# Recurrent layers of a fused transformer kernel: steps of one half of the batches between the products of the other

## The chip, the cores and the metric

The kernel runs on one core of a Trainium2 chip. The metric is the device time of one execution in microseconds (us), the median of several runs. Five engines work from queues of their own, each in the order in which its program was written, and meet only at semaphores: TensorE (PE in the profile, with PEld for its weight loads), VectorE (DVE), ScalarE (ACT), GpSimd (POOL), and SyncE (SP), which here issues the DMAs.

## The reference, cut to what matters

Four layers follow each other: a latent attention block, two recurrent layers of the RWKV kind, and a block with two cross attentions and an MLP. The change concerns the two recurrent layers, which differ in their weights alone. B = 4 batches, T = 256 tokens, E = 256 channels in h = 32 heads of s_ = 8.

```python
xa = _ln(x, ln1_w, ln1_b)
sx = concat([state[:, 1:2] - xa[:, :1], xa[:, :-1] - xa[:, 1:]], axis=1)
xxx = einsum('blfd,fde->blfe', tanh((xa + sx * maa_x) @ maa_w1).reshape(b, l, 5, DM), maa_w2)
xm = xa[:, :, None] + sx[:, :, None] * (maa_stack + xxx)
xk, xw, xv, xr, xg = (xm[:, :, j] for j in range(5))
w = exp(-exp(time_decay + tanh(xw @ td_w1) @ td_w2)).reshape(b, l, h, s_)
r, k, v = xr @ Wr.T, xk @ Wk.T, xv @ Wv.T          # each (b, l, h, s_)
g = silu(xg @ Wg.T)
def step(s, rkvw):
    r_t, k_t, v_t, w_t = rkvw
    a = k_t[..., :, None] * v_t[..., None, :]
    out = einsum('bhi,bhij->bhj', r_t, u * a + s)
    s = a + w_t[..., :, None] * s
    return (s, out)
og = groupnorm(scan(step, s0, rkvw)) * gn_w + gn_b
x1 = x + og * g @ Wo.T
xc = _ln(x1, ln2_w, ln2_b);  sx2 = shift(xc)
kk = square(relu((xc + sx2 * ffn_maa_k) @ Wfk.T));  rr = sigmoid((xc + sx2 * ffn_maa_r) @ Wfr.T)
return x1 + rr * (kk @ Wfv.T)
```

## The kernel before

`X` holds the 1024 tokens (N = B * T) by token in 8 tiles of 128. A recurrent layer keeps its channels on the partitions, as 2 channel tiles (`CT`) of 128, with all 1024 tokens along a row. PSUM has 8 banks of 512 float32 columns, so each product of a layer fills two banks for each channel tile, one for each 512 tokens. `rwkv(r)` (r = 0, 1) is written once for each engine, and the whole layer goes through its stages one after the other:

- **Stages ahead of the steps** (TensorE lines 709 to 775). The layer norm with its transposes (L530), the shift (L1138, L1142), the token mix `Z` (L717, tanh at L1463), then five rounds: a low-rank product `lora` (L735), a mix on VectorE (L1166, L1170), and the products by the weights (L746), which ScalarE takes out of PSUM (L1469 to L1489) into the keys `KC`, values `VC`, receptances `RC`, decays `WE` and gates `GC`. Then the bonus `BON` (L1174, L774, L1184) and the values split into a high and a low part (`VS`, L1487, L1180).
- **16 steps**, one for each channel tile and each of the 8 columns j of a head's state. `spread(it)` (L787) repeats value column j over its head by two float32r products into PSUM; VectorE multiplies by the keys into `AE` (L1190) after copying the start state in (L1188), and runs the recurrence over all tokens as one scan into `SE` (L1198); GpSimd multiplies by the receptances into `RS` (L1741); TensorE adds the head's sum into the output bank (L805). The spread of step it + 2 is issued ahead of the sum of step it. `AE`, `SE` and `RS` have two buffers each.
- **Stages behind the steps**: the group norm (L1492 to L1500, L814, L1202, L1204), the output product (L827) added into `X` (L1209), the second norm and shift, and the channel mix (L838, L848, L855, L1221, L1223). Two pieces of preparation for the cross attention lie in between: `prep_keys` (L688, 32 products with one column) and `prep_values` (L697), whose weights SP reloads (`PREP`).

Each engine's program is in this order, with nothing of the next stage or layer ahead of it:

```python
for it, (ct, j) in enumerate(steps):
    if it + 2 < len(steps):
        spread(it + 2)
    ...
    pe.wait_ge(r_rs, 16 * r + it + 1)
    for half in range(2):
        last = mm(PS[:, 2 * ct + half, :], RED[:, j, :], RS[it % 2][:, half * HALF:(half + 1) * HALF], ...)
    last.then_inc(r_red, 1)
```

Of the kernel before, what the change touches and what calls it, by code (L numbers as in the profile page):

```python
# [16 lines left out]
P = 128  # L17
# [58 lines left out]
MIX_ORDER = [FW, FK, FV, FR, FG]  # L76

# [46 lines left out]
def build(nc, d, out, stop=9):  # L124
# [66 lines left out]
    def cv(name, k=0):  # L191
# [48 lines left out]

    c1 = Carve()
    XA = c1(CT * B * TX, "p (c b t) -> p c b t", c=CT, b=B)
    WE = c1(CT * B * TX, "p (c b t) -> p c b t", c=CT, b=B)
    at_sx = c1.at
    SX = c1(CT * N, "p (c n) -> p c n", c=CT)
    XX = c1(CT * N, "p (c n) -> p c n", c=CT)
    Z = c1(2 * N, "p (k n) -> p k n", k=2)
    at_x5 = c1.at
    X5 = [c1(CT * N, "p (c n) -> p c n", c=CT) for _ in range(2)]

    VS = [nc.alloc_sbuf_tensor_at(name, [P, CT * N], F32R, offset=arena_at + 4 * at)[:, :].rearrange("p (c n) -> p c n", c=CT)
          for name, at in (("r_v_high", at_sx), ("r_v_low", at_x5 + CT * N))]
    KC = c1(CT * N, "p (c n) -> p c n", c=CT)
    VC = c1(CT * N, "p (c n) -> p c n", c=CT)
    RC = c1(CT * N, "p (c n) -> p c n", c=CT)
    GC = c1(CT * N, "p (c n) -> p c n", c=CT)
    DL = XX[0:DD, 0, :]
    AE = [c1(B * TX, "p (b t) -> p b t", b=B) for _ in range(2)]
    SE = [c1(B * TX, "p (b t) -> p b t", b=B) for _ in range(2)]
    RS = [XX[:, k, :] for k in range(2)]  # L260
    BON = c1(CT * N, "p (c n) -> p c n", c=CT)
    XH1 = XX.rearrange("p c n -> p (c n)").rearrange("p (i e) -> p i e", i=NT)
    CEN, SQ = X5[0], X5[1]
    GRS = Z
    Y = XX
    RELU, KK, RR = KC, VC, RC.rearrange("p c n -> p (c n)").rearrange("p (i e) -> p i e", i=NT)
    GT = GC.rearrange("p c n -> p (c n)").rearrange("p (i e) -> p i e", i=NT)
    RWB = c1(NRW)
    RW = [RWA[:, :], RWB]

# [68 lines left out]
    r_xx, r_z, r_zt, r_lora, r_tmp, r_x5 = (sem(f"r_{x}") for x in ("xx", "z", "ztanh", "lora", "mixtmp", "mixed"))  # L339
    r_unit, r_uev, r_rku, r_bon, r_bn = (sem(f"r_{x}") for x in ("unit", "unit_ev", "rku", "bonus", "bonus_v"))  # L340
    r_rep, r_ae, r_se, r_rs, r_red, r_o = (sem(f"r_{x}") for x in ("rep", "k_by_v", "state", "rstate", "red", "outs"))
    r_sq, r_var, r_rstd, r_y, r_wo, r_x1 = (sem(f"r_{x}") for x in ("sq", "var", "rstd", "y", "wo", "x1"))
    r_xkr, r_kk, r_kk2, r_rr, r_rrd, r_kv, r_x2 = (sem(f"r_{x}") for x in ("xkr", "kk", "kk2", "rr", "rrd", "ffn_v", "x2"))
    r_we0, r_sel, r_vh, r_vl = sem("r_we0"), sem("r_spread_sel"), sem("r_v_high"), sem("r_v_low")
# [64 lines left out]
    with block:  # L409
# [3 lines left out]
        def _(sp):  # L413
# [46 lines left out]
            if stop >= 3:  # L460
# [11 lines left out]
                sp.wait_ge(r_x2, 2 * NT)  # L472
# [37 lines left out]
            done = {1: m_x, 2: r_x2, 3: m_x}[min(stop, 3)]  # L510
            base = {1: 0, 2: NT, 3: NT}[min(stop, 3)]
            for i in range(NT):
                sp.wait_ge(done, base + i + 1)
                sp.dma_start(out[i * P:(i + 1) * P, :], X[:, i, :]).then_inc(stored, 16)
# [4 lines left out]
        def _(pe):  # L519
# [161 lines left out]
            def prep_keys(a):  # L681

                pe.wait_ge(ld_prep, 32 * a + 16)
                pe.wait_ge(a_dv, a + 1)
                for h in range(H3):
                    bias_k = CV[:, CAT[f"bias_k{a + 1}"] + h:CAT[f"bias_k{a + 1}"] + h + 1]
                    for ct in range(CT):
                        mm(PS[:, 3, ct * H3 + h:ct * H3 + h + 1], PREP[:, h, ct * P:(ct + 1) * P], bias_k, start=True, stop=True)  # L688
                mm(PS[0:32, 3, CT * H3:(CT + 1) * H3], ONES32[:, :], QK[a], start=True, stop=True).then_inc(a_gp, 1)

            def prep_values(a):

                pe.wait_ge(ld_prep, 32 * a + 32)
                pe.wait_ge(ld_bo, 16 * (a + 1))
                DVH = DV[a].rearrange("p (h k) -> p h k", k=17)
                for h in range(H3):
                    mm(PS[0:17, 7, 0:E], DVH[:, h, :], PREP[:, h, :], start=h == 0, stop=False)  # L697
                mm(PS[0:17, 7, 0:E], LAST17, BO[a], start=False, stop=True).then_inc(a_bvp, 1)

            def rwkv(r):  # L700
                def w(name, pattern=None, **s):
                    at, n = RW_COLS[name]
                    a = RW[r][:, at:at + n]
                    return a.rearrange(pattern, **s) if pattern else a

                def big(name):
                    return w(name, "p (c n) -> p c n", c=CT)

                norm_transposes(1 + 2 * r, XH1)
                pe.wait_ge(ld_rw[r], 16)  # L710

                pe.wait_ge(r_xx, 2 * r + 2)
                W1 = big("w1")
                for k, (lo, hi) in enumerate(((0, 128), (128, 160))):
                    for half in range(2):
                        for ct in range(CT):
# [21 lines left out]
                def product(lhsTs, rhss, rows=P):  # L738
# [3 lines left out]
                    if u >= 2:  # L742
                        pe.wait_ge(r_uev, 11 * r + u - 1)
# [1171 lines left out]
```

## Time and profile before

| | us |
|---|---|
| median of 3 runs | 2077.03 |
| lowest and highest of them | 2075.44, 2081.76 |
| the profiled execution | 2079.2 |
| its span, first to last instruction | 2077.4 |
| VectorE busy in the span | 1383.1 (67%) |
| TensorE busy in the span | 1863.5 (90%) |
| mean granted TensorE clock | 0.954 |

The profile is of one execution. The profiled execution's 2079.2 us are its span and 1.8 us around it. Busy shares are averages over four layers with different limits, so the rows below are read stage by stage. A matmul of float32 values appears as two records, one of float32r as one; the end of a matmul record is modelled, so the distance between starts is its price. A granted clock of 1.00 is 2.4 GHz, one of 0.50 is 1.2 GHz.

### The profile page before, as it was taken

To read this page: it belongs to the slowest core of one execution; us is meant where nothing else is said; L and a number is where in the kernel's file an instruction comes from. 1 tells how busy PE (TensorE), PEld (TensorE's weight loads), DVE (VectorE), ACT (ScalarE), POOL (GpSimd) and SP (SyncE) were. 2 spreads that over 40 slices of the span, in tenths; PEclk is the share of its full clock that TensorE was granted. 3 is DMA by queue.
4 is the path that set the end of the run, shared out by engine and by line. 5 is a ranking of instruction groups with operands and counts; after the bars stand their busy time and mean duration, and the time that the engine had idled before them with its cause. 6 is when DMAs were issued, how large, how long until landed. Compare 5 with 4: busy or idle time off the path is not lost.

```text
span 2077.4 us, 30579 instructions
## 1 busy us (share of the span) xinstructions
PE 1863.5 (90%) x10184; PEld 1410.3 (68%) x10184; DVE 1383.1 (67%) x2930; ACT 917.8 (44%) x1963; POOL 516.2 (25%) x912
## 2 busy tenths in 40 slices
PE   7888898978697967699999999996999999999979
PEld 4545455633364435488889888885888898888856
DVE  6566574047945495557888888875578778787740
ACT  2444454221032302345555555553455555555531
POOL 3000001001400041123443434422243433434210
PEclk9999999999978997789999999998999999999979
DMA  3000002020020001200000000000000000000010
GB/s 134 16 1 16 1 1 101 1 101 0 0 81 0 0 0 41 72 9 14 21 13 15 20 13 20 8 16 18 9 14 22 20 8 20 13 20 10 1 41 21
DMA packets 18503, 48.38 MB, mean 23 GB/s; under 512 B 2292, under 2 KB 8823, under 8 KB 16631
## 3 DMA queue, kind: packets, MB, share of 16 engines
q1 hardware_dynamic: 18424, 47.33, 6.9%
q8 instruction: 49, 0.80, 0.2%
q14 instruction: 30, 0.25, 0.0%
HBM read 46.21 MB, written 1.05 MB: 23 GB/s over the span
## 4 chain that ended last, share of the span: by engine, by line
PE 51%; DVE 6%; issue 3%; ACT 2%; POOL 0%; DVEq 0%; ACTq 0%
PE psum L870 40%; PE psum L907 5%; PE psum L543 1%; PE psum L551 1%; ACT arena L1549 1%; DVE a_probs_low L1323 1%; DVE small L1272 1%; PE psum L530 1%; PE psum L688 1%; PE psum L827 0%; PE psum L971 0%; DVE arena L1043 0%; DVE x_by_token L1297 0%; PE psum L697 0%; PE psum L848 0%
## 5 line engine op out<-in xcount | busy, mean ns | idle before, releaser
L1644 POOL TENSOR_TENSOR arena<-arena,small 128x32 f32<-128x32 f32 x256 | 61.6, 241 | 704.1 <-DVE small L1284 704.1
L1549 ACT ACTIVATE arena<-psum,small 128x512 f32<-128x512 f32 x256 | 175.8, 687 | 134.3 <-DVE small L1278 130.9
L870 PE MATMUL psum<-a_probs_high,a_values_high 128*128 128x256 f32 x512 | 147.7, 289 | 36.0 <-issue 21.2
L1272 DVE TENSOR_REDUCE small<-psum 128x1 f32<-128x512 f32 x256 | 174.4, 681 | 3.7 <-PE psum L870 3.7
L1323 DVE TENSOR_TENSOR a_probs_low<-psum,a_probs_high 128x512 fp32r<-128x512 f32 x256 | 176.1, 688 | 1.0 <-ACT a_probs_high L1573 0.9
L1645 POOL TENSOR_SCALAR arena<-arena,small 128x480 f32<-128x480 f32 x256 | 171.6, 670 | 0.0
L1540 ACT ACTIVATE a_keys_high<-psum,arena 128x512 fp32r<-128x512 f32 x128 | 88.1, 688 | 162.4 <-PE psum L870 162.4
L907 PE MATMUL psum<-selections,arena 128*128 128x128 f32 x1024 | 154.8, 274 | 0.0
L1573 ACT ACTIVATE a_probs_high<-psum 128x512 fp32r<-128x512 f32 x256 | 151.9, 594 | 2.4 <-PE psum L907 0.7
L870 PE MATMUL psum<-a_value_weights_high,ctx_high 128*128 128x256 f32 x512 | 145.0, 283 | 0.4 <-DVE a_queries_low L1253 0.3
L870 PE MATMUL psum<-a_probs_low,a_values_high 128*128 128x256 f32 x512 | 144.3, 282 | 0.0
L870 PE MATMUL psum<-a_probs_high,a_values_low 128*128 128x256 f32 x512 | 144.3, 282 | 0.0
L870 PE MATMUL psum<-a_value_weights_high,ctx_low 128*128 128x256 f32 x512 | 143.4, 280 | 0.0
L870 PE MATMUL psum<-a_value_weights_low,ctx_high 128*128 128x256 f32 x512 | 142.9, 279 | 0.0
L1741 POOL TENSOR_TENSOR arena<-arena 128x1024 f32<-128x1024 f32 x32 | 70.0, 2187 | 290.4 <-DVE arena L1198 290.4
L1434 ACT ACTIVATE arena<-psum 128x512 f32<-128x512 f32 x192 | 112.8, 597 | 65.2 <-PE psum L637 62.8
L1538 ACT ACTIVATE a_values_high<-psum 128x512 fp32r<-128x512 f32 x128 | 76.6, 598 | 135.5 <-PE psum L870 135.5
L907 PEld LDWEIGHTS psum<-selections,arena 128*128 128x128 f32 x1024 | 123.1, 141 | 13.4 <-issue 0.4
L870 PEld LDWEIGHTS psum<-a_probs_high,a_values_high 128*128 128x128 f32 x512 | 96.5, 189 | 47.7 <-issue 45.2
L1253 DVE SCALAR_TENSOR_TENSOR a_keys_low<-psum,arena,a_keys_high 128x512 fp32r<-128x512 f32 x128 | 95.9, 749 | 46.8 <-ACT a_keys_high L1540 46.5
L870 PE MATMUL psum<-ctx_high,a_weights_high 128*128 128x512 f32 x256 | 102.8, 402 | 11.1 <-DVE a_rows_low L1242 11.1
L870 PE MATMUL psum<-a_keys_high,a_queries_high 128*128 128x512 f32 x256 | 110.1, 430 | 2.1 <-ACT arena L1549 1.3
(241 smaller groups left out, 4916.3 us busy)
## 6 DMA issues: line engine op xcount, KB each, us to landing
arena<-in_wp SPq DMA_DIRECT2D x32, 257.0 KB, 2.6
arena<-in_w SPq DMA_DIRECT2D x4, 1024.0 KB, 6.0
ctx_by_channel<-in_wqt SPq DMA_DIRECT2D x2, 2048.0 KB, 11.6
ctx_by_channel<-in_wof SPq DMA_DIRECT2D x2, 2048.0 KB, 8.1
arena<-in_wo SPq DMA_DIRECT2D x32, 128.0 KB, 2.0
arena<-in_wv SPq DMA_DIRECT2D x16, 256.0 KB, 2.7
rwkv_weights<-in_rw SPq DMA_DIRECT2D x1, 3040.0 KB, 9.8
arena<-in_rw SPq DMA_DIRECT2D x1, 3040.0 KB, 10.0
```

What stands on the lines that cost most here:

```text
L870: ins = mm(out, x[u], y[v], start=k == 0 and j == 0, stop=k == len(lhsTs) - 1 and j == len(PARTS) - 1)
L907: ins = pe.transpose(PS[:, T_BANKS[n % 2], k * P:(k + 1) * P], P3[:, n % 4, k * P:(k + 1) * P], IDENT)
L1253: ins = dve.scalar_tensor_tensor(dst, bank, WB[p][:, WHICH[what]:WHICH[what] + 1], high.bitcast(F32), ALU.add, ALU.subtract)
L1272: dve.tensor_reduce(small(0, n, p), PS[:, n % 2, :], AX.X, ALU.max).then_inc(a_mx, 1)
L1323: dve.tensor_tensor(PT3[n // 2 % 2][1][:, :, cols], PS[:, T_BANKS[n % 2], :].rearrange("p (k n) -> p k n", k=KT3), PT3[n // 2 % 2][0][:, : ...
L1434: A(PT0[c % 4][:, r, :], PS[:, 4 + t % 2, :], ACT.Exp, scale=1.0 / D0).then_inc(p_exp, 1)
L1538: ins = A(dst, bank.rearrange("p (k n) -> p k n", k=2), ACT.Copy)
L1540: ins = A(dst, bank, ACT.Identity, bias=WB[p][:, WHICH[what]:WHICH[what] + 1])
L1549: A(P3[:, n % 4, :], PS[:, n % 2, :], ACT.Exp, bias=small(1, n, p), scale=SCALE3, accum_out=small(2, n, p)).then_inc(a_exp, 1)
L1573: A(PT3[n // 2 % 2][0][:, :, (n % 2) * P:(n % 2 + 1) * P], PS[:, T_BANKS[n % 2], :].rearrange("p (k n) -> p k n", k=KT3), ACT.Copy).then_i ...
L1645: pool.tensor_scalar(row[:, LEAD:], row[:, LEAD:], rec, 1.0, ALU.mult, ALU.mult).then_inc(a_p, 1)
L1741: pool.tensor_tensor(RS[it % 2].rearrange("p (b t) -> p b t", b=B), SE[it % 2][:, :, 0:T], RC[:, ct, :].rearrange("p (b t) -> p b t", b=B) ...
```

## The change

The four batches are cut into two halves of two batches (512 tokens). Every buffer of a layer (`XA`, `WE`, `SX`, `KC`, `SE` and the rest) exists once for each half, in a class `Half` with half the columns; half h owns PSUM banks 4h to 4h + 3, and every product of a half fills one bank for each channel tile. The semaphores are doubled likewise. A table `PLACES`, made by `places()`, gives one order for all engines: first the stages ahead of the steps for half 0 of layer 0, then four phases, then the stages behind the steps for half 1 of layer 1. In a phase the 16 steps of one half have two places each, an even one (spread, copy and multiplication into `AE`) and an odd one (scan, product by the receptances); between the places stand the stages of the other half, evenly spread: 16 groups in the first phase, 37 in the second (behind the steps of layer 0, half 0, then ahead of them in layer 1), 29 in the third, 21 in the fourth. `prep_keys` and `prep_values` are cut into four parts each. The sum of step it - 1 is issued at the odd place of step it, so that TensorE asks for a product by the receptances one step later than it was made.

Names of the parts: n1a, n1b, n1c (first norm), shift1, z, lora0 to lora4, mix0 to mix4, prod0 to prod4, bon1 to bon3 (bonus, value split) ahead of the steps; g0, g1, g2 (group norm), pk (`prep_keys`), wo, x1, n2a to n2c, pv (`prep_values`), shift0, fk, fr, fv, x2 behind them.

```diff
+HB = B // 2
+HN, HT = HB * T, NT // 2
+STEPS = CT * S8
+def places():
+    out = [(None, x) for x in before_steps(0, 0)]
+    phases = [((0, 0), before_steps(0, 1)), ((0, 1), after_steps(0, 0) + before_steps(1, 0)),
+              ((1, 0), after_steps(0, 1) + before_steps(1, 1)), ((1, 1), after_steps(1, 0))]
+    for (r, h), groups in phases:
+        for k in range(2 * STEPS):
+            lo, hi = (len(groups) * x // (2 * STEPS) for x in (k, k + 1))
+            out.append(((r, h, k), [y for x in groups[lo:hi] for y in x]))
+        out.append(((r, h, 2 * STEPS), []))
+    return out + [(None, x) for x in after_steps(1, 1)]
...
-                for it, (ct, j) in enumerate(steps):
-                    if it + 2 < len(steps):
-                        spread(it + 2)
...
+            def rwkv_step(r, h, place):
+                it, odd = divmod(place, 2)
+                if place == 0:
+                    rwkv_spread(r, h, 0)
+                    rwkv_spread(r, h, 1)
+                if not odd and 1 <= it < STEPS - 1:
+                    rwkv_spread(r, h, it + 1)
+                if odd and it > 0:
+                    rwkv_reduce(r, h, it - 1)
+                if it == STEPS:
+                    rwkv_reduce(r, h, it - 1)
...
+            def rwkv():
+                for step, parts in PLACES:
+                    if step:
+                        rwkv_step(*step)
+                    for part in parts:
+                        rwkv_part(*part)
...
+                if not odd:
+                    chain.link(dve.tensor_copy(AE[:, :, 0], S0[:, ct, j, H.batches]))
+                    dve.wait_ge(r_rep[h], STEPS * r + it + 1)
+                    dve.tensor_tensor(AE[:, :, 1:TX], by_batch(half_bank(h, 2 + it % 2)), by_batch(H.KC[:, ct, :]), ALU.mult).then_inc(r_ae[h], 1)
+                    return
...
+                dve.wait_ge(r_ae[h], STEPS * r + it + 1)
+                if it >= 2:
+                    dve.wait_ge(r_rs[h], STEPS * r + it - 1)
+                dve.tensor_tensor_scan(SE.rearrange("p b t -> p (b t)"), H.WE[:, ct, :, :].rearrange("p b t -> p (b t)"),
+                                       AE.rearrange("p b t -> p (b t)"), 0.0, ALU.mult, ALU.add).then_inc(r_se[h], 1)
```

**VectorE, the last rows ahead of the first step of layer 0.** Before, the bonus and value split of all tokens and then the steps without a break:

```order
L1174 SCALAR_TENSOR_TENSOR arena<-arena,channel_vectors 128x1024 x2
L1180 TENSOR_TENSOR r_v_low<-arena,r_v_high 128x1024 x2
L1184 TENSOR_TENSOR arena<-psum,arena 128x1024 x2
L1188 COPY arena<-start_states 128x4
L1190 TENSOR_TENSOR arena<-psum,arena 128x4x256
L1198 SCALAR_TENSOR_TENSOR arena<-arena 128x1028
```

Now, in the first phase, two steps of half 0 (L1215 copy, L1217 multiplication, L1225 scan) with a mix of half 1 (L1274, L1279) behind the second scan:

```order
L1215 COPY arena<-start_states 128x2
L1217 TENSOR_TENSOR arena<-psum,arena 128x2x256
L1225 SCALAR_TENSOR_TENSOR arena<-arena 128x514
L1274 SCALAR_TENSOR_TENSOR arena<-psum,channel_vectors,arena 128x512 x2
L1279 TENSOR_TENSOR arena<-arena 128x512 x2
```

The mixes stood ahead of all steps; they now stand between the scans of the other half, and each operation has half the columns.

**TensorE, in the middle of the steps of layer 0.** Before, the sum of one step and the spread two steps on, alone:

```order
L805 MATMUL psum<-arena,selections 128x512 x2
L787 MATMUL psum<-r_v_high,spread 128x512
L787 MATMUL psum<-r_v_low,spread 128x512
L787 MATMUL psum<-r_v_high,spread 128x512
L787 MATMUL psum<-r_v_low,spread 128x512
L805 MATMUL psum<-arena,selections 128x512 x2
```

Now (L838 spread, L848 and L850 the sum, L793 a lora and L803 products of the other half):

```order
L850 MATMUL psum<-arena,selections 128x512
L793 MATMUL psum<-arena,rwkv_weights 128x512 x2
L803 MATMUL psum<-arena,rwkv_weights 128x512 x6
L838 MATMUL psum<-r_v_high_59,spread 128x512
L838 MATMUL psum<-r_v_low_60,spread 128x512
L848 MATMUL psum<-arena,selections 128x512
```

Eight products of the other half stand between a sum and the next spread.

**TensorE, behind the last step of layer 0.** Before, the mean products (L814), `prep_keys` in one piece and the output product:

```order
L814 MATMUL psum<-arena,selections 128x512 x4
L688 MATMUL psum<-channel_vectors,ctx_by_channel 128x1 x32
L689 MATMUL psum<-bias_key_bq,ones 32x16
L827 MATMUL psum<-rwkv_weights,arena 128x256 x16
```

Now, in the second phase (L740 and L742 `prep_keys`, L894 the output product of half 0, L838 and L850 steps of half 1):

```order
L740 MATMUL psum<-channel_vectors,ctx_by_channel 128x1 x8
L850 MATMUL psum<-arena,selections 128x512
L740 MATMUL psum<-channel_vectors,ctx_by_channel 128x1 x8
L742 MATMUL psum<-bias_key_bq,ones 32x16
L838 MATMUL psum<-r_v_high_61,spread 128x512
L838 MATMUL psum<-r_v_low_62,spread 128x512
L894 MATMUL psum<-rwkv_weights,arena 128x256 x8
```

The preparation and the output product are now spread over the steps of the other half.

## Rows read from the trace of the kernel before

**Rows 1.** Busy time by stretch: stages ahead of, in and behind the steps of layer 0.
```profile
core 0: us, PE busy (x) PEld busy (x) DVE busy (x) ACT busy (x) POOL busy (x), PEclk, DMA share, GB/s
413.00:498.50 85.50, 74.34 (x181) 32.70 (x179) 43.26 (x55) 23.60 (x26) 1.13 (x3) 0.94 0.15 61
498.50:567.30 68.80, 46.33 (x125) 22.24 (x124) 67.37 (x46) 1.94 (x2) 32.83 (x15) 0.99 0.00 0
567.30:638.00 70.70, 62.50 (x241) 43.62 (x240) 30.61 (x69) 23.43 (x31) 2.31 (x3) 0.81 0.17 60
```
**Rows 2.** Timeline of VectorE (start, us, line): last write ahead, first step, last write.
```profile
415.65 0.42 DVE L1052 TENSOR_TENSOR x_by_token<-psum,ctx_by_channel 128x256 f32<-128x256 f32 x1 [2.70 <-PE psum L551]
...
497.17 0.16 DVE L1188 COPY arena<-start_states 128x4 f32<-128x4 f32 x1
...
862.60 0.42 DVE L1223 TENSOR_TENSOR x_by_token<-arena,x_by_token 128x256 f32<-128x256 f32 x1
```
**Rows 3.** Timeline of VectorE: the first scan, and a step in the middle.
```profile
498.56 2.30 DVE L1198 TENSOR_TENSOR_SCAN arena<-arena 128x1028 f32<-128x1028 f32 x1
...
509.73 1.21 DVE L1190 TENSOR_TENSOR arena<-psum,arena 128x1024 f32<-128x1024 f32 x1
511.03 3.15 DVE L1198 TENSOR_TENSOR_SCAN arena<-arena 128x1028 f32<-128x1028 f32 x1
514.10 0.14 DVE L1188 COPY arena<-start_states 128x4 f32<-128x4 f32 x1
```
**Rows 4.** Timeline of POOL: a product by the receptances, and a smaller one.
```profile
509.84 2.19 POOL L1741 TENSOR_TENSOR arena<-arena 128x1024 f32<-128x1024 f32 x1 [2.23 <-DVE arena L1198]
...
866.93 0.72 POOL L1613 TENSOR_TENSOR a_weights_low<-arena,a_weights_high 128x256 fp32r<-128x256 f32 x1
```
**Rows 5.** Timeline of PE: transposes, products, a sum, two spreads, preparations, last products.
```profile
419.31 3.84 PE L530 MATMUL psum<-selections,arena 128*128 128x128 f32 x16 [3.69 <-DVE arena L1043]
...
453.84 10.66 PE L746 MATMUL psum<-arena,rwkv_weights 128*128 128x512 f32 x24
...
512.08 1.98 PE L805 MATMUL psum<-arena,selections 128*128 128x512 f32 x4 [1.52 <-POOL arena L1741]
...
514.13 0.39 PE L787 MATMUL psum<-r_v_low,spread 128*128 128x512 f32 x1
514.36 0.40 PE L787 MATMUL psum<-r_v_high,spread 128*128 128x512 f32 x1
...
577.11 11.14 PE L688 MATMUL psum<-channel_vectors,ctx_by_channel 128*128 128x1 f32 x64
...
605.24 8.01 PE L697 MATMUL psum<-ctx_by_channel,bias_value_less 128*17 128x256 f32 x32
...
628.31 7.07 PE L855 MATMUL psum<-rwkv_weights,arena 128*128 128x256 f32 x32
```
**Rows 6.** Timeline of VectorE: operations of 512 and 256 columns, and two last products.
```profile
600.84 2.67 DVE L1043 TENSOR_SCALAR arena<-x_by_token,mean_var,token_rstd 128x256 f32<-128x256 f32 x8
...
634.74 0.41 DVE L1221 TENSOR_TENSOR arena<-psum,arena 128x256 f32<-128x256 f32 x1
...
635.86 0.41 DVE L1221 TENSOR_TENSOR arena<-psum,arena 128x256 f32<-128x256 f32 x1
...
880.65 2.48 DVE L1242 TENSOR_TENSOR a_rows_low<-arena,a_rows_high 128x512 fp32r<-128x512 f32 x4
...
890.19 0.75 DVE L1253 SCALAR_TENSOR_TENSOR a_keys_low<-psum,arena,a_keys_high 128x512 fp32r<-128x512 f32 x1 [0.65 <-ACT a_keys_high L1540]
```
**Rows 7.** Timeline of ACT: half a row out of PSUM, and a table load.
```profile
432.93 0.60 ACT L1463 ACTIVATE arena<-psum 128x512 f32<-128x512 f32 x1 [7.67 <-PE psum L717]
...
575.26 1.28 ACT L1497 ACT_TABLE_LOAD   x1
```
**Rows 8.** Busy time in stretches of 4 us, as rows 1 (granted clock third from the right).
```profile
429.00:433.00 4.00, 3.86 (x5) 1.82 (x6) 0.00 (x0) 0.07 (x1) 0.00 (x0) 0.50 0.19 82
...
576.00:580.00 4.00, 4.00 (x29) 3.28 (x29) 0.00 (x0) 3.96 (x5) 0.00 (x0) 0.98 0.00 0
580.00:584.00 4.00, 4.00 (x20) 4.00 (x21) 2.89 (x3) 1.99 (x2) 0.00 (x0) 0.50 0.02 4
```

More of the change, by code:

```diff
@@ L76, with before_steps, after_steps @@
 MIX_ORDER = [FW, FK, FV, FR, FG]
+HB = B // 2
+HN, HT = HB * T, NT // 2
+STEPS = CT * S8
+PK_PARTS = 4
+def before_steps(r, h):
+    names = ["we n1a", "n1b", "n1c", "shift1", "z lora0", "mix0", "lora1 prod0", "mix1", "lora2 prod1", "mix2", "lora3 prod2",
+             "mix3", "lora4 prod3", "mix4 bon1", "prod4 bon2", "bon3"]
+    return [[(n, r, h) for n in x.split()] for x in names]
+def after_steps(r, h):
+    names = ["g0", "g1"] + ([f"pk{k}" for k in range(PK_PARTS)] if h == 0 else []) + ["g2", "wo", "x1", "n2a", "n2b", "n2c"]
+    names += ([f"pv{k}" for k in range(PK_PARTS)] if h == 0 else []) + ["shift0", "fk", "fr", "fv", "x2"]
+    return [[(n, r, h) for n in x.split()] for x in names]
+def places():
[8 more added lines that the diff above has]
+    return out + [(None, x) for x in after_steps(1, 1)]
+PLACES = places()
 H3, D3 = 16, 128
@@ L470, in _ @@
                 sp.dma_start(CTXT, d["ctxT"]).then_inc(ld_ctx, 16)
[L472 removed]
+                for h in range(2):
+                    sp.wait_ge(r_x[h], 2 * NT)
                 for a in range(2):
@@ L679, in perceiver, with prep_keys @@
                 mlp(0, 0, XN0, W1_0, W2_0, HID0)
[L681 to L685, printed above, removed]
+            def prep_keys(a, part):
+                if part == 0:
+                    pe.wait_ge(ld_prep, 32 * a + 16)
+                    pe.wait_ge(a_dv, a + 1)
+                    pe.wait_ge(r_sq[0], CT * a + CT)
+                for h in range(H3 // PK_PARTS * part, H3 // PK_PARTS * (part + 1)):
@@ new lines, in rwkv_z @@
+            def rwkv_z(r, h):
+                H, W1 = HALVES[h], by_tile(r, "w1")
+                if h == 0:
+                    pe.wait_ge(ld_rw[r], 16)
+                pe.wait_ge(r_shift[h], 6 * r + 2)
+                for k, (lo, hi) in enumerate(((0, 128), (128, 160))):
+                    for ct in range(CT):
+                        last = mm(half_bank(h, k)[0:hi - lo, :], W1[:, ct, lo:hi], H.XX[:, ct, :], start=ct == 0, stop=ct == CT - 1)
+                    last.then_inc(r_z[h], 1)
@@ new lines, in half_sums, with rwkv @@
+            def half_sums(h, done, count, term):
+                for i in range(HT + 1):
+                    if i < HT:
+                        term(i).then_inc(done, 1)
+                    if i > 0:
+                        dve.wait_ge(done, count + i)
+                        chain.link(dve.bn_stats(STAT[:, HT * h + i - 1, :], X[:, HT * h + i - 1, :]))
+            def rwkv():
+                for step, parts in PLACES:
+                    if step:
+                        rwkv_step(*step)
+                    for part in parts:
+                        rwkv_part(*part)
@@ L1229, in cross @@
+            def cross(a):
+                if a:
+                    dve.wait_ge(a_x, NT)
+                else:
+                    for h in range(2):
+                        dve.wait_ge(r_x[h], 2 * NT)
                 n = chain.link(dve.memset(PBA[:, :, H3:17], 1.0))
-                norm(5 + a, X, XH3, False)
+                norm(1 + a, X, XH3, False)
                 if a == 0:
@@ L1518, in cross, with rwkv @@
+            def rwkv():
+                for _, parts in PLACES:
+                    for part in parts:
+                        rwkv_part(*part)
             def cross(a):
@@ L1670, in cross @@
                 if a == 0:
-                    pool.wait_ge(r_x2, 2 * NT)
+                    for h in range(2):
+                        pool.wait_ge(r_x[h], 2 * NT)
                 else:
```

712 lines of the change are left out of this document (376 added, 336 removed).

## The prediction

> **What bounds the kernel now.** I read the busy time by stretch first, to see which engine is full where. In the recurrent layers no engine is full throughout: ahead of the steps of layer 0 TensorE is busy 74.3 of 85.5 us and VectorE 43.3; in the steps VectorE is busy 67.4 of 68.8 us and TensorE 46.3; behind them TensorE has 62.5 of 70.7 us and VectorE 30.6 [rows 1]. Layer 1 repeats this. The stages are a chain through three engines, so each stage pays for its own engine while another stands idle; the reader is to see in rows 1 that the bound changes from PE to DVE and back. The timeline gives the length: from the end of the last write ahead of the layers (415.65 + 0.42 = 416.07) to the end of the last write of layer 1 (862.60 + 0.42 = 863.02) there are **446.95 us** [rows 2]. Work outside is unchanged, so I price this stretch alone.
>
> **Prices at half the columns.** A matmul's work does not change: two halves of 512 columns are what one product of 1024 was. A 512-column float32 product costs 10.66 / 12 = 0.89 us (24 records, two each), one of 256 columns 7.07 / 16 = 0.44, a transpose 3.84 / 16 = 0.24, a spread 0.23 a record, a sum after a wait 1.98 / 2 = 0.99 [rows 5]. So for a half, **ahead of the steps** TensorE has 36 products and 8 transposes (z 4, loras 10, prod0 2, prod1 6, prod2 to prod4 12, bonus 2): 33.9 us. **In the steps**: 16 x (0.46 + 0.99) + 2 centring products: 25.0. **Behind them**: 18 products' worth and 8 transposes: 17.9. `prep_keys` ran 11.14 us, but 0.98 granted clock shows 29 records in 4 us and 0.50 shows 20 [rows 8], each 4 us with little else, so at full clock about 0.11 a record, 7.4 us in all (bounds 7.0 and 11.4); `prep_values` took 8.01 [rows 5], 7.6 with its last product at full clock.
>
> VectorE: a tensor_tensor of 512 columns is 2.48 / 4 = 0.62, with a scalar too 0.75 busy, of which I take 0.70 from start to start; a norm tile is 2.67 / 8 = 0.33; an added tile of x2 is 635.86 - 634.74 = 1.12 [rows 6]. Ahead: norm 2.4 with its small operations, shift 2.6, five mixes of 2.6, bonus and split 3.9: 22.1. Behind: g2 2.8, x1 3.9, norm 2.4, shift 4.0, x2 4.9: 18.0.
>
> A **half step** on VectorE has no row. Before, a step is 4.37 us from multiplication to next copy [rows 3]. The first scan, with POOL idle, took 2.30; the one at 511.03 took 3.15, and POOL's product from 509.84 to 512.03 lay over its first 1.00 us [rows 3, 4]. So POOL held the scan up by 0.85 us. A half scan is 1.15, copy and multiplication 0.82. POOL's half product lies between 0.72 (256 columns) and 2.19 (1024) [rows 4]; on the line, 1.2. It starts with the end of a scan, so some 0.4 us of it lie over the next scan. A half step is then 2.35, between 1.97 (nothing in the way) and 3.1 (all of POOL's product in the way). Twice that is 4.70 for 4.42: halving costs about 0.3 x 32 = 9 us of VectorE.
>
> The Trainium skill (SBUF — State Buffer, Who interferes with whom) says that a VectorE instruction with two SBUF inputs and a GpSimd instruction that reads SBUF share a read port, and that the second to start is blocked until the first ends. The trace agrees to 0.15 us (0.85 of 1.00). By the rule alone the half step would be 2.45, and the whole 6 us longer.
>
> **The four phases.** In each, one half's steps and the other's stages share the queues. Sums, VectorE / TensorE: phase one 37.6 + 22.1 = 59.7 / 25.0 + 33.9 = 58.9; phase two 37.6 + 18.0 + 22.1 = 77.7 / 25.0 + 17.9 + 15.0 + 33.9 = 91.8; phase three 77.7 / 76.8; phase four 55.6 / 57.9. With only the greater of each: 59.7 + 91.8 + 77.7 + 57.9 = 287. But the queues hand work to each other, and each is in order: a part that waits holds the step behind it. I walked each phase place by place with these prices and let every part start when its engine and its input were free:
> - Phase one, 65: VectorE waits 0.6 for the first spread, 1.6 at mix0 (z, tanh and lora0 are 6 us, two steps 4.7), 0.8 for a spread behind prod2, 0.9 for the receptances, 1.4 for the bonus.
> - Phase two, 100: TensorE is the bound and waits itself, 2.5 for the norm's rows, 1.3 in fr for a table load of 1.28 and the sigmoid [rows 7], 2.8 for shift1, 0.6 for a tanh of 0.60 [rows 7]; VectorE ends 1 to 2 after it.
> - Phase three, 90: VectorE waits 4.6 for fv, 3.1 for lora0, 2.6 and 2.4 for lora3 and lora4 behind prod1 and prod2, 1.7 and 2.3 at the bonus, less what its own later work takes back.
> - Phase four, 63: TensorE's preparation and fv hold the last steps.
>
> Sum 318, **and 5 for some 100 hand-overs at 0.05**. **First half of layer 0, alone:** before, 416.07 to 497.17 is 81.1 for all tokens; half is 40.5, and table loads, small operations and z at half clock (0.50 [rows 8]) do not halve: 46 (40 to 50). **Last half of layer 1, alone:** 70.7 [rows 1] less the two preparations is 51.6; half is 26, the four table loads around it, the norm's small operations and the clock, which fell to 0.50 where TensorE had stood idle or had one-column products [rows 8], stay: 37 (28 to 42). Altogether 46 + 323 + 37 = 406 against 447: **41 us less**.
>
> Costed at nothing: ScalarE's table loads double, 14 more of 1.28 [rows 7], but it is busy 23.6, 1.9 and 23.4 us in the three stretches [rows 1], and most loads lie ahead of a wait; without that cover, 18 us. SP's reload between the two preparations had 605.24 - 588.25 = 17 us [rows 5] and has about 10 in my walk: 0 to 7 us if late. The queue of POOL gets only the two memsets besides its products. The second read of the sums (one step on) costs VectorE nothing, since the scan needs POOL's product of two steps before.
>
> 2079.2 - 41 = **2038** for the profiled execution, whose time is 2 us above the median of 2077.0. About 0.3% (6 us) is what a measurement of this kernel can tell from no change.
>
> **Rivals.**
> 1. **Fuller overlap.** The waits of the walk fall into slack that I did not see, and each phase costs the greater sum: 46 + 287 + 37 = 370, 77 less, 2002. For it: spreads run a step ahead, `AE`, `SE` and `RS` are doubled. Against: phases one and three have nearly equal sums on both engines, where any order mismatch shows. 0.15.
> 2. **The port.** Parts behind a scan may not cover POOL's product but be blocked by it, so that all of it stands in VectorE's way: 0.8 more for each of 64 half steps, 51, of which phase two (14 us of slack on VectorE) hides 13: 38 more, 2076. It decides from 0.55 us more a step (35 / 64), where the gain falls to 0.3%. For it: 0.85 us of 1.00 lost now [rows 3, 4]. Against: a mix begins with operations that read PSUM. 0.12. The skill's rule above allows the other way round too: a VectorE part that starts first keeps POOL out, and the sums come late.
> 3. **Queues in the way (slower).** A multiplication on VectorE waits for its spread, and the spread stands behind the other half's products on TensorE (lora2 and prod1 are 8 x 0.89 = 7.1 us, VectorE's lead is three places, 3.5 us). If the stages then run as in series, the stretch is 46 + 37 + 3 x 45 + 3 x 36 + 30 (preparations) + 64 x 2.35 = 506, 59 more, 2138. It decides where less than 59 of the 273 us of stages in the phases are covered. For it: TensorE waited 1.5 us for POOL in every step [rows 5]. Against: the walk has that wait a step later, and the lead is short only behind prod1. 0.10.
>
> **How the numbers follow.** The forecast's own case (2020 to 2060) has 0.55, the rivals 0.15, 0.12 and 0.10; 0.08 is for prices a little worse than mine, 2060 to 2072. The range 2004 to 2072 leaves out the slower case and half of the fullest overlap. Faster by over 0.3%: 0.55 + 0.15 + 0.08 and a third of the port case, 0.82; within it 0.08; slower 0.10.
>
> **What would show it.** Right: the first scan of the changed kernel some 46 us after the layers begin; four phases of 65, 100, 90 and 63 us; half scans of 1.2 to 1.6 us; TensorE above 0.95 of the clock in the phases; VectorE's waits in them for TensorE at mix0, bonus and fv. Wrong: a half step above 2.7 us (the port), VectorE waiting on TensorE at most steps (rival 3), or hardly ever (rival 1); a first or last part far from 46 and 37.

## The result and the profile after

| | before | changed |
|---|---|---|
| median (us) | 2079.5, 6 runs (2075.4 to 2081.8) | 2064.1, 6 runs (2060.9 to 2069.1) |
| ratio | | 0.993, interval 0.991 to 0.995 |
| span of the profiled execution | 2077.4 | 2064.6 |
| stretch of the recurrent layers in it | 446.95 | 431.2 |
| mean granted TensorE clock, whole span | 0.954 | 0.956 |

The change gains 15 us; 41 were forecast. The stretch holds it: 15.8 us less. The rest of the program, which the change does not touch, took between 1629 and 1640 us in the thirteen executions profiled here (span less stretch: 1630.5 before, 1633.4 changed), so from here on stretches are compared, not whole times. Each is of one execution, but parts that an edit leaves alone repeat closely: phase one is 66.0 us in the changed kernel and in experiments 1, 5 and 6.

VectorE's timeline of the changed kernel gives the ends of the stretch and of its first part: last write ahead, first step of half 0, last write of layer 1, as [rows 2].

```profile
414.29 0.42 DVE L1125 TENSOR_TENSOR x_by_token<-psum,ctx_by_channel 128x256 f32<-128x256 f32 x1 [2.69 <-PE psum L601]
...
461.52 0.16 DVE L1215 COPY arena<-start_states 128x2 f32<-128x2 f32 x1
...
845.45 0.42 DVE L1315 TENSOR_TENSOR x_by_token<-arena,x_by_token 128x256 f32<-128x256 f32 x1
```

The windows view, cut at the first step of each phase and behind the last write of x2 in phase four, gives six parts: head, phases one to four, tail (columns as [rows 1]; the granted clock is third from the right).

```profile
414.71:461.52 46.81, 37.55 (x80) 14.21 (x80) 23.30 (x45) 15.60 (x23) 1.12 (x3) 0.89 0.27 111
461.52:527.51 65.99, 59.42 (x148) 26.08 (x148) 57.12 (x91) 15.40 (x25) 19.29 (x18) 0.97 0.00 0
527.51:637.56 110.05, 98.75 (x316) 53.35 (x316) 72.91 (x133) 32.44 (x51) 18.97 (x18) 0.92 0.11 39
637.56:735.34 97.78, 81.61 (x216) 40.74 (x216) 72.23 (x133) 30.10 (x46) 19.33 (x18) 0.93 0.00 1
735.34:804.45 69.11, 63.51 (x236) 39.55 (x237) 50.11 (x90) 15.78 (x26) 18.94 (x16) 0.90 0.17 61
804.45:845.87 41.42, 23.40 (x69) 14.37 (x67) 16.65 (x44) 14.15 (x21) 0.00 (x0) 0.79 0.00 0
```

The forecast was 46, 65, 100, 90, 63 and 37, and 5 for hand-overs. Head and phase one came out, 2 us over; phases two to four and the tail are 28 over. With the 5 for hand-overs set against it the stretch is 25 longer than forecast (431.2 for 406). The windows show where: in phases two to four TensorE is busy 98.8, 81.6 and 63.5 us, and its work was priced at 91.8, 76.8 and 57.9. That is 17 us of busy time without one product more, and the clock stands at 0.90 to 0.93 where the forecast wanted above 0.95.

TensorE's timeline shows the same instructions at two prices: the first and last piece of `prep_keys` in phase two, the output product behind it, z in phase two, fk in phase three and in the tail.

```profile
530.86 1.84 PE L740 MATMUL psum<-channel_vectors,ctx_by_channel 128*128 128x1 f32 x16
...
540.85 3.41 PE L740 MATMUL psum<-channel_vectors,ctx_by_channel 128*128 128x1 f32 x16
...
545.43 4.81 PE L894 MATMUL psum<-rwkv_weights,arena 128*128 128x256 f32 x16
...
595.06 5.44 PE L780 MATMUL psum<-arena 128*128 128x512 f32 x8 [2.41 <-DVE arena L1238]
...
665.55 6.25 PE L901 MATMUL psum<-arena,rwkv_weights 128*128 128x512 f32 x8 [2.20 <-DVE arena L1238]
...
828.96 6.46 PE L901 MATMUL psum<-arena 128*128 128x512 f32 x8 [5.21 <-DVE arena L1238]
```

z and fk have 4 products of 0.89, 3.6 us; they take 5.4 to 6.5. Windows of 4 us show the clock in the key products, in z and in fk:

```profile
539.00:543.00 4.00, 4.00 (x14) 2.97 (x15) 2.43 (x3) 0.00 (x0) 1.10 (x1) 0.50 0.00 0
...
595.00:599.00 4.00, 3.94 (x5) 1.09 (x6) 1.81 (x2) 0.60 (x1) 1.09 (x1) 0.58 0.00 0
...
667.00:671.00 4.00, 4.00 (x6) 1.54 (x5) 2.71 (x5) 0.60 (x1) 2.27 (x2) 0.54 0.00 0
```

It falls to 1.2 GHz at two kinds of place: within the one-column products, where TensorE is busy without a break, and where it stood idle or half idle just before. VectorE's waits (engine, line, what it waited for, us in total, times, longest) are the rest of the overrun's candidates: at spreads (L1217), at x2 for fv (L1313) and at the mixes for lora (L1274).

```profile
DVE arena L1217 <- PE psum L838: 26.0, 18, 4.4
DVE arena L1313 <- PE psum L922: 17.1, 3, 6.1
DVE arena L1274 <- PE psum L793: 16.9, 7, 5.4
DVE x_by_token L1306 <- PE psum L894: 10.4, 6, 5.9
```

### The profile page after: what moved, and what is told of

Its sections match the earlier page's. It is cut to its first block, busy times and chain, and to the rows that moved or that the text cites. A ratio compares the mean times of both kernels' runs of the same rounds, so it can differ in the third digit from the quotient of the medians.

```text
span 2064.6 us, 30981 instructions
## 1 busy us (share of the span) xinstructions
PE 1865.2 (90%) x10184; PEld 1408.4 (68%) x10184; DVE 1395.0 (68%) x3122; ACT 944.7 (46%) x2035; POOL 522.9 (25%) x948
## 4 chain that ended last, share of the span: by engine, by line
PE 55%; DVE 6%; issue 3%; ACT 3%; POOL 0%; DVEq 0%; ACTq 0%; POOLq 0%
PE psum L944 40%; PE psum L981 5%; PE psum L601 1%; PE psum L593 1%; PE psum L850 1%; ACT arena L1678 1%; PE psum L803 1%; DVE a_probs_low L1434 1%; DVE small L1383 1%; PE psum L901 1%; PE psum L1068 1%; PE psum L1045 1%; PE psum L894 0%; DVE x_by_token L1408 0%; PE psum L740 0%
## 5 line engine op out<-in xcount | busy, mean ns | idle before, releaser
L1863 POOL TENSOR_TENSOR arena<-arena 128x512 f32<-128x512 f32 x64 | 76.3, 1192 | 308.4 <-DVE arena L1225 287.1
L981 PEld LDWEIGHTS psum<-selections,arena 128*128 128x128 f32 x1024 | 123.1, 141 | 13.0
L1401 DVE TENSOR_TENSOR a_heads_low<-psum,a_heads_high 128x256 fp32r<-128x256 f32 x128 | 54.4, 425 | 86.4 <-ACT a_heads_high L1683 86.4
```

What stands on the lines that cost most here:

```text
L981: ins = pe.transpose(PS[:, T_BANKS[n % 2], k * P:(k + 1) * P], P3[:, n % 4, k * P:(k + 1) * P], IDENT)
L1863: pool.tensor_tensor(by_batch(H.RS[it % 2]), H.SE[it % 2][:, :, 0:T], by_batch(H.RC[:, ct, :]), ALU.mult).then_inc(r_rs[h], 1)
```

## The experiments

Theory C: the walk was right at full clock, and TensorE's lower clock inside the phases and the tail is what it left out. Theory Q: parts that wait in the in-order queues hold the phases up, and the clock falls only where there is slack. Theory P: POOL's product blocks VectorE. All lengths below are of the stretch in the profiled execution, in the order head, phases one to four, tail.

**1. Key products 112 columns wide** (changed kernel; the constants' columns are put in another order, so that 112 lie behind each).

```diff
-                for h in range(H3 // PK_PARTS * part, H3 // PK_PARTS * (part + 1)):
-                    bias_k = CV[:, CAT[f"bias_k{a + 1}"] + h:CAT[f"bias_k{a + 1}"] + h + 1]
-                    for ct in range(CT):
-                        mm(PS[:, 1, ct * H3 + h:ct * H3 + h + 1], PREP[:, h, ct * P:(ct + 1) * P], bias_k, start=True, stop=True)
+                for n in range(CT * H3 // PK_PARTS * part, CT * H3 // PK_PARTS * (part + 1)):
+                    ct, h = divmod(n, H3)
+                    bias_k = CV[:, CAT[f"bias_k{a + 1}"] + h:CAT[f"bias_k{a + 1}"] + h + 112]
+                    mm(PS[:, 1, n:n + 112], PREP[:, h, ct * P:(ct + 1) * P], bias_k, start=True, stop=True)
```

> The 32 one-column products of prep_keys take 112 columns each (the first of them is the column that is wanted, the others are written over or not read). Theory C (clock): the phases overran because TensorE fell to the lower clock (0.50 in the records at 539 to 547 and 751 to 759, in and behind these products, 9.6 and 10.0 us for them against 7.4 priced). With wide products the clock stays at 1.00 there, the four pieces take 1.8 to 2.0 us each, phase two goes from 110 to 104-106, phase four from 70 to 64-66, the kernel 8 to 10 us faster than the changed kernel (2054 to 2056). Theory Q (queues): the clock falls where there is slack, and what holds the phases is parts that wait in order; then the clock rises and the time moves by less than 3 us (2061 to 2064).

Measured: 423.6 (46.6, 66.0, 106.6, 98.6, 62.9, 42.9), 7.6 less. Phases two and four and the last piece in each, from the windows view and TensorE's timeline:

```profile
529.48:636.08 106.60, 95.22 (x316) 50.16 (x316) 72.36 (x134) 32.53 (x51) 18.95 (x18) 0.95 0.11 40
...
734.64:797.54 62.90, 57.25 (x236) 34.66 (x237) 49.86 (x90) 15.76 (x26) 18.91 (x16) 1.00 0.19 67
```
```profile
541.24 1.93 PE L741 MATMUL psum<-channel_vectors,ctx_by_channel 128*128 128x112 f32 x16
...
751.07 1.93 PE L741 MATMUL psum<-channel_vectors,ctx_by_channel 128*128 128x112 f32 x16
```

More columns made the piece shorter, 1.93 for 3.41. Phase four fell further than expected (62.9 for 64 to 66), to the prediction's 63, and phase two a little less (106.6 for 104 to 106). Both theories had been stated for the kernel's time too, and by that alone Q would have won: 2062.2 (2056.9 to 2065.7), 0.992 of before (0.990 to 0.995), lies in Q's 2061 to 2064. But 1639.8 us of the profiled execution lie outside the stretch, against 1633.4 in the changed kernel; the stretch itself moved by 7.6, where Q allowed less than 3, and on that ground Q falls.

**2. The sum back in its own step** (changed kernel).

```diff
-                if odd and it > 0:
-                    rwkv_reduce(r, h, it - 1)
-                if it == STEPS:
-                    rwkv_reduce(r, h, it - 1)
+                if odd and it < STEPS:
+                    rwkv_reduce(r, h, it)
```

> The sum of a step is asked for at the odd place of its own step, as before the change; the interleaving stays. TensorE then waits at each odd place for a scan (1.23) and POOL's product (1.19) that have only just begun. Theory C and the prediction's walk: in phases one and three 16 waits of some 1 to 1.5 us each stand in TensorE's way with parts behind them, in all 64 steps 40 to 80 us slower (2105 to 2145). Rival: the sums wait in TensorE's slack, since a scan leads by the parts between the places: within 10 us of the changed kernel.

Measured: 2151.6, beyond the highest value expected (2145); stretch 509.9 (46.8, 94.9, 126.3, 123.1, 79.1, 39.7), 79 us more, at the top of the 40 to 80 expected. TensorE's waits in the phases:

```profile
PE psum L850 <- POOL arena L1861: 74.9, 29, 6.4
```

In the changed kernel this wait is 12.7 us, 8 times. Two other things grew with it. VectorE's waits for spreads, which stand behind the sums in TensorE's queue, are 53.2 us for 26.0; and the clock in the phases is 0.84 to 0.88, so that TensorE is busy 391.3 us of the stretch for 364.2. How the 79 us divide among the three is not shown.

**3. Halves without interleaving** (changed kernel; each phase's stages behind its 16 steps).

```diff
-            out.append(((r, h, k), [y for x in groups[lo:hi] for y in x]))
-        out.append(((r, h, 2 * STEPS), []))
+            out.append(((r, h, k), []))
+        out.append(((r, h, 2 * STEPS), [y for x in groups for y in x]))
```

> The halves and the prices stay, but each phase's stages stand behind its 16 steps instead of between them. It shows what halving alone costs and what the interleaving covers. From the parts of the changed kernel: head 47, tail 41, four times 16 steps of 2.35 to 2.6 (150 to 166), three times 47 of stages ahead, three times 41 behind, preparations 16: stretch 520 to 535, against 447 before and 431 changed, kernel 2150 to 2170. If it comes out nearer 447 (2080), halving is free and the interleaving covers little.

Measured: 2160.3, stretch 523.3, both where expected. Halving without interleaving costs 76 us against 446.95; the interleaving takes back 92 (the sum is asked for one step later in this run too). Interleaving with the sum in its own step (experiment 2) stands only 13 below it.

This run also shows steps of a half with no part between them. From 470.70 to 501.05 us 13 steps take 2.33 us each, where the prediction had 2.35. All scans (line, count, busy, mean ns):

```profile
L1225 DVE TENSOR_TENSOR_SCAN arena<-arena 128x514 f32<-128x514 f32 x64 | 101.2, 1581 | 6.3 <-issue 0.4
```

**4. POOL's product cut to 8 of 256 tokens** (changed kernel; the product for the other 248 tokens of each batch is left out, and the sums read old values there).

```diff
-                    pool.tensor_tensor(by_batch(H.RS[it % 2]), H.SE[it % 2][:, :, 0:T], by_batch(H.RC[:, ct, :]), ALU.mult)...
+                    pool.tensor_tensor(by_batch(H.RS[it % 2])[:, :, 0:8], H.SE[it % 2][:, :, 0:8], by_batch(H.RC[:, ct, :])[:, :, 0:8], ALU.mult)...
```

> POOL multiplies 8 of the 256 tokens of each batch by the receptances (the rest of RS is not computed): the sums read old values elsewhere. It shows what POOL's product costs in the phases. Theory P (port): scans and parts are held up by 0.4 to 0.5 us a step, 64 of them 26 to 30 us, nearly all on the path: 2036 to 2042. Theory C: VectorE has slack in phases two and four, 0.45 counts in phases one and three only, and part of it: 8 to 15 us (2049 to 2056).

Measured: 2050.6, stretch 417.1 (46.6, 64.8, 107.3, 94.7, 61.8, 42.0), 14 less; the first three phases give 1.2, 2.7 and 3.1, the fourth 7.4, with its clock up from 0.90 to 0.97 and TensorE busy 59.0 us for 63.5. The total is theory C's 8 to 15, but theory C had put it into phases one and three. The scans in the phases (line, count, busy, mean ns), with POOL cut and in the changed kernel:

```profile
L1225 DVE TENSOR_TENSOR_SCAN arena<-arena 128x514 f32<-128x514 f32 x64 | 78.5, 1227 | 5.1 <-issue 0.4
```
```profile
L1225 DVE TENSOR_TENSOR_SCAN arena<-arena 128x514 f32<-128x514 f32 x64 | 85.8, 1340 | 5.1 <-issue 0.4
```

Between the parts of the other half a scan loses 0.11 us on average to POOL; without such parts, in experiment 3, it lost 0.35. Other VectorE operations lose some as well: its busy time in the stretch fell by 16.6, or 0.26 for each of the 64 half steps, and the stretch by less. Theory P, 26 to 30 us nearly all on the path, falls.

**5. The gaps filled** (changed kernel; TensorE alone gets parts `fill`, n products of 512 columns that nobody reads, ahead of the named part in its group).

```diff
+FILL = {(0, 0, "n2c"): "fill2n2c", (1, 0, "n1c"): "fill2n1c", (1, 0, "z"): "fill2z", (0, 1, "wo"): "fill3wo",
+        (0, 1, "n2c"): "fill2n2c", (0, 1, "fk"): "fill3fk", (1, 1, "n1c"): "fill2n1c", (1, 1, "z"): "fill1z",
+        (1, 1, "wo"): "fill6wo", (1, 1, "n2c"): "fill3n2c", (1, 1, "fk"): "fill5fk"}
...
+                if name[:4] == "fill":
+                    if name[5] == "n":
+                        pe.wait_ge(r_x[h], NT * r + (HT if name[6] == "2" else 0))
+                    for _ in range(int(name[4])):
+                        mm(half_bank(h, 0 if name[5:] == "wo" else 2), IDENT, RW[0][:, 0:HN], start=True, stop=True)
```

> TensorE gets products of 512 columns that nobody reads (0.89 each, 1 to 6 of them), directly ahead of the parts for which it stood idle: n2c, n1c and z in phase two, wo, n2c, fk, n1c and z in phase three, wo, n2c and fk in the tail. Theory C: idle time ahead of them is why the clock was 0.50 in z (5.44 against 3.6), wo (5.15 and 5.76 against 3.5), fk (6.25 and 6.46 against 3.6) and the transposes (2.30 against 1.5). With the gaps filled these parts run at 1.00 and the lengths fall: phase two by 2 to 3, phase three by 4 to 6, tail by 4 to 5, stretch 418 to 422 against 431. Theory Q: phases two and three are held by waits of VectorE, and the late parts end as before: stretch 427 to 431 but for the tail, where all is one chain. Third case: the products stand in the way of steps and parts: above 431.

Measured: 2057.1, stretch 422.6 (46.8, 66.0, 109.9, 94.2, 69.1, 36.6), 8.6 less: 3.6 in phase three and 4.8 in the tail. The stretch is just above theory C's 418 to 422. Phase two gave 0.2 for the 2 to 3 expected, and z was not helped. TensorE's timeline shows the two unread products ahead of it, and z:

```profile
591.27 1.88 PE L873 MATMUL psum<-rwkv_weights,selections 128*128 128x512 f32 x4
595.15 5.44 PE L783 MATMUL psum<-arena 128*128 128x512 f32 x8 [2.00 <-DVE arena L1246]
```

The unread products ran at full clock, 2.00 us passed, and z took the 5.44 of the changed kernel.

**6. Wide key products and filled gaps together** (edits 1 and 5).

> The wide key products and the filled gaps together. Theory C: the two clock costs add, 7.6 (measured with the wide products alone) and 9 to 13: stretch 411 to 415, phases 66, 101 to 104, 92 to 94, 63, tail 37, nearly the prediction's walk (65, 100, 90, 63, 37), kernel 2043 to 2050. Theory Q: stretch 419 to 424.

Measured: **2048.3** (2046.7 to 2049.7), 0.984 of before (0.982 to 0.987), stretch 409.8. The six parts from the windows view, and from TensorE's timeline the unread products ahead of z, z, and fk:

```profile
416.42:463.00 46.58, 37.30 (x80) 14.23 (x80) 23.32 (x46) 15.59 (x23) 1.12 (x3) 0.89 0.27 112
463.00:529.02 66.02, 59.58 (x148) 26.22 (x148) 57.12 (x91) 15.38 (x25) 19.31 (x18) 0.97 0.00 0
529.02:632.48 103.46, 97.69 (x328) 51.16 (x328) 72.94 (x134) 32.32 (x51) 19.36 (x18) 0.98 0.12 41
632.48:726.69 94.21, 84.65 (x238) 41.95 (x238) 71.89 (x134) 29.98 (x46) 19.36 (x18) 1.00 0.00 1
726.69:789.60 62.91, 57.24 (x236) 34.64 (x237) 49.85 (x90) 15.77 (x26) 18.92 (x16) 1.00 0.19 67
789.60:826.21 36.61, 30.45 (x97) 16.95 (x95) 16.65 (x44) 14.15 (x21) 0.00 (x0) 1.00 0.00 1
```
```profile
588.78 2.50 PE L874 MATMUL psum<-rwkv_weights,selections 128*128 128x512 f32 x4
591.62 3.79 PE L784 MATMUL psum<-arena 128*128 128x512 f32 x8 [0.34 <-DVE arena L1247]
...
659.24 3.60 PE L910 MATMUL psum<-arena,rwkv_weights 128*128 128x512 f32 x8
```

The stretch beats theory C's lowest value: the two edits take 21.4 together, and 7.6 and 8.6 alone. Of the 5.2 that this is above their sum, some 3 lie in phase two (6.6, against 3.4 and 0.2), and 2.3 in phase three and the tail, which the wide products alone had made 0.8 and 1.5 longer. A part of phase two's gain is luck: the lower clock was still there (0.82 and 0.75 in the windows from 584 to 588 and 588 to 592), but it met the sum, the spread and the unread products, 2.50 us for the 1.88 of experiment 5, and was over when z came. All of VectorE's waits at x2 are still there (17.1 us), so these did not make the 21.4.

**7. Places by time** (changed kernel; each group gets places in proportion to `ROOM`, the time of TensorE and ScalarE in it).

```diff
+ROOM = {"g0": 2.4, "g1": 6.8, "g10": 1.8, "wo": 3.5, "n2a": 3.0, "n2c": 3.1, "fk": 3.6, "fr": 5.0, "fv": 3.6, "n1a": 3.0, "n1c": 3.1,
+        "z": 7.0, "prod0": 3.6, "prod1": 7.2, "prod2": 5.4, "prod3": 5.4, "prod4": 5.4}
...
+        at = [int(2 * STEPS * sum(room[:i]) / sum(room)) for i in range(len(groups))]
```

> The stages of the other half are not spread evenly over the 32 places: each gets places by the time that TensorE and ScalarE need for it before VectorE can go on (z with lora0 7.0, prod1 with lora2 7.2, fr 5.0, fk and fv 3.6, a part of VectorE alone 0.3). Theory Q: VectorE's waits at x2 (6.1 each), mix0 (5.4 and 3.9), the bonus (2 to 4) and the spreads shrink by half, since steps run ahead in them: 8 to 15 less, mostly in phases two and three: stretch 416 to 423. Theory C: the clock falls as before, and VectorE's waits move to other places: stretch 428 to 434.

Measured: 2080.0, stretch 444.8 (46.8, 73.7, 114.8, 101.1, 68.6, 39.7), 14 more, outside both. Phase one, which had come out as walked, lost 8. VectorE's waits at x2 and at the mixes for lora fell (17.1 to 9.7 and 16.9 to 8.0 us), and those at the spreads rose from 26.0 to:

```profile
DVE arena L1221 <- PE psum L842: 59.8, 22, 6.6
```

**8. Places by time with both clock edits.**

> All three: places by time, wide key products, filled gaps. If clock and waits are separate causes, the savings add: stretch 400 to 408, kernel 2032 to 2042. If the clock is all, as with wide products and filled gaps alone. If the places by time make TensorE's gaps longer than the filling, between the two.

Measured: 2054.7 (2051.8 to 2063.4), 0.987 (0.984 to 0.989), stretch 421.6: longer than experiment 6 by the 7.7 of phase one and 4 of phase three, which none of the three cases had expected.

**9. One empty group between fv and x2, and between z with lora0 and mix0** (on experiment 6).

```diff
-    ... "shift1", "z lora0", "mix0", ...
+    ... "shift1", "z lora0", "", "mix0", ...
-    ... "fr", "fv", "x2"]
+    ... "fr", "fv", "", "x2"]
```

> Wide key products and filled gaps as before (stretch 409.8), and one empty group between fv and x2 and between z with lora0 and mix0, so that a half step more runs on VectorE ahead of each part that waits. Theory Q for what is left: VectorE's waits at x2 and mix0 shrink by 1 to 2 us each in phases one to three, stretch 403 to 407. Rival (the waits are a chain: x2 later makes the next norm later by as much): 408 to 413.

Measured: 2047.5 (2045.4 to 2052.3), 0.984 (0.982 to 0.985), stretch 412.3. VectorE's waits in the phases of experiment 6, at spreads and at x2:

```profile
DVE arena L1226 <- PE psum L842: 20.5, 16, 2.9
DVE arena L1322 <- PE psum L931: 17.1, 3, 6.1
```

and of this one:

```profile
DVE arena L1226 <- PE psum L842: 35.3, 16, 7.4
...
DVE arena L1322 <- PE psum L931: 0.3, 2, 0.2
```

The wait at x2 is gone and comes back at the spreads. At the mixes for lora, where it was to shrink too, it did not (15.2 us, now 16.6). The stretch lies where the rival put it, though not by moved waits alone: phase three is 2.9 longer than in experiment 6, at a clock of 0.96 for 1.00.

**10. The kernel before with the lag alone** (in `rwkv(r)`, the sum of step it - 1 behind the spread of step it + 2).

```diff
+                    if it == 0:
+                        continue
+                    it, (ct, j) = it - 1, steps[it - 1]
+                    reduce(it, ct, j)
+                reduce(15, 1, 7)
```

> The kernel before, with the sum of a step taken one step on and nothing else. Theory (the lag is worth 79 us only where other parts stand behind a sum; alone it takes TensorE's 1.5 us of waiting for POOL out of steps that VectorE bounds): stretch 444 to 448, kernel 2073 to 2081, no change. Rival: the sums did hold the spreads and so VectorE: 10 us or more faster.

Measured: 2082.2, stretch 446.9 against 446.95. In the old order, alone, the lag is worth nothing.

**11. The kernel before at a fuller clock** (wide keys as in experiment 1; unread products ahead of layer 1's first transposes and z (5 each), behind the last sum (3) and ahead of the second norm's transposes (5)).

```diff
+                def fill(n):
+                    for _ in range(n):
+                        mm(PS[:, 4, :], IDENT, RW[0][:, 0:HALF], start=True, stop=True)
```

> The kernel before, with key products 112 columns wide and unread products in the gaps ahead of the transposes and z of layer 1, behind the last step's sum and ahead of the second norm's transposes. If the lower clock cost the kernel before as much as the changed one (mean 0.90 in the stretch against 0.92): stretch 447 less 4 for each of the two key products and 2 to 4 for each of six gaps, 425 to 433, and interleaving at a full clock is worth 15 to 23. If the clock was a cost of the changed kernel above all: 437 to 445, and it is worth 27 to 35.

Measured: 2066.8 (2064.1 to 2069.6), 0.994 (0.992 to 0.996), stretch 433.1, 13.9 less and where the first case ends. The stages between the two stretches of steps, from the windows view of the kernel before:

```profile
567.28:722.18 154.90, 136.76 (x405) 74.76 (x404) 71.57 (x122) 47.11 (x57) 2.31 (x3) 0.85 0.08 27
```

and of this one:

```profile
563.24:708.27 145.03, 136.36 (x442) 71.05 (x440) 71.56 (x122) 46.56 (x57) 2.31 (x3) 0.98 0.08 29
```

So two edits that leave the order alone bring the kernel before about as far as the whole change did; with the clock edits on both sides the change is worth 433.1 - 409.8 = 23.3 us.

## Why the prediction came out as it did

- **Which way: right.** The half's head (46.8 for 46), phase one (66.0 for 65), and the trade that the sum rests on: stages beside steps.
- **The step that failed is the price of TensorE's work in phases two to four, and the size of the allowance in the tail.** The text took every product in the phases at its full-clock price, `prep_keys` at 7.4, and forecast "TensorE above 0.95 of the clock in the phases". [rows 8] had shown that the clock falls in one-column products and behind idle time, and the same walk had TensorE wait 2.5, 2.8 and more ahead of n2c and shift1's product; it charged head and tail for that and the phases nothing. Measured: `prep_keys` 9.6 and 10.0 us from the sum of its four pieces, clock 0.90 to 0.93, and with wide key products and filled gaps the stretch is 21.4 shorter: 16.4 in phases two to four, and 4.8 in the tail, whose 11 us above its half (37 for 26) were too few. Of the 25 us missed this is 21.
- **What the forecast had counted as the interleaving's gain was partly the clock's.** The 447 us of before hold 13.9 us that the two clock edits remove (experiment 11). The forecast set a walk at full clock against these 447, so that the 13.9 went to the order's credit, and did not put in the 21.4 that the changed order has. The measured 15.8 is 13.9 + 23.3 - 21.4; the forecast of 41 is 13.9 + 23.3 and 3.8 of other error: phases two and three took 103.5 and 94.2 in experiment 6 for 100 and 90, head and phase one 1.6 more, and the 5 for hand-overs stand against it.
- **The half step on VectorE was right for steps side by side and too dear between parts.** 0.4 us of POOL was put into each. Experiment 3 has 2.33 us a step for the 2.35 forecast, its scans 0.35 longer than with POOL cut. Inside the interleaving the scans lost 0.11, and all of VectorE's operations together 0.26 a half step. The sums hid the difference in phases two and four, which TensorE bounds. The Trainium skill (SBUF — State Buffer, Who interferes with whom) has a VectorE instruction with two SBUF inputs and a GpSimd reader exclude each other, whoever starts first. What is seen fits: the scans' median is 1.23 us with POOL's whole product and with a thirty-second of it, and the longest 1.74 and 1.23; most scans between parts simply met no product. Rival 2 did not happen. (VectorE's terms ahead of the steps add up to 21.9, not the 22.1 of the text; nothing hangs on it.)
- **The lag of the sum was priced at nothing, with the right reason for VectorE and without the price of leaving it out.** It is worth 79 us inside the interleaving and 0 without (experiments 2 and 10). Without it the stretch is 509.9, near the 506 that rival 3 gave for stages run as in series, but from another start: TensorE's sums waited for POOL, and VectorE's multiplications for the spreads behind them. Stages that really run in series took 523.3 (experiment 3), 17 above rival 3's price. As for rival 3 in the changed kernel, spreads were waited for 18 times in 64 steps, 26 us, not at most steps; 20.5 us of it are still there in experiment 6, so it did not decide.
- **Waits.** VectorE did wait at mix0, at x2 for fv and at the bonus, as the walk had it, up to 6.1 us at a place. Two attempts to remove them gained nothing (7 and 9): they came back at the spreads. Rival 1 would have needed them gone.
- The 18 us for ScalarE's added table loads, without cover, did not come: in experiment 6, with the clock nearly full, each part stands within 4.2 us of the forecast. SP's reload was not late either: the pieces of `prep_values` start without a wait in TensorE's rows in both phases (558.02 and 775.73).

The Trainium skill (TensorE: Matmul & The Clock Gate, HAM oscillation — how this bites in real kernels) describes a kernel that falls back to the lower clock at each wait between its bursts of matmuls and pays at every burst. The phases show it in part: z in phase two, and wo and fk in phase three and the tail, take 5.1 to 6.5 us where 3.5 or 3.6 are due, each behind a gap of 2.2 to 6.3 us, and 3.6 to 3.8 in experiment 6. But it is not so at each wait: in phase two the transposes of n2c, behind 2.61 us, took 1.74, those of n1c, behind 3.06, took 2.30, and z stayed slow in experiment 5 behind unread products and 2.00 us.

What stays open: why the lower clock met z in experiment 5 and the work ahead of it in experiment 6; what the last 4 of the 25 us are made of; whether narrower products than 112 columns, or fewer unread ones, would hold the clock as well, which was not tried; and the wait of fr for a table load (1.4 us in each phase), which was not tried either.

## What to carry to other kernels

Price an interleaving at the clock that its own order will get: wherever the plan has TensorE wait or run very narrow products, take the parts behind it at the lower price, or give it something to do. Before crediting an order with a gain, put the same clock remedies into the old order; here they were worth as much as the change. When another queue's work is laid between dependent steps, check every in-order wait between them: asking for a result one step later was worth nothing in the old order and 79 us in the new one.

## What the runs showed of the hardware

TensorE's rows can be full while its clock falls: 4.00 of 4.00 us busy at 0.50 with one column a product [rows 8], and all of phase four at 1.00 with 112, at 1.93 us for 8 products against 1.84 at their fastest and 3.41 at their slowest. Fourteen products that nobody reads, some 12 us of TensorE's time at 0.89 each, shortened the tail from 41.4 to 36.6. They are no guarantee: the two ahead of z in phase two ran at full clock in experiment 5 and z did not (5.44 us), and in experiment 6 it was the other way round (2.50 for the two, 3.79 for z). VectorE's scan of 514 columns takes 1.23 us beside a short product on POOL, 1.34 on average in the interleaving and 1.58 where the steps stand side by side.
